# A transformer layer on TensorE: the router in four column quarters, z turns ahead of the value products, a shorter selection on VectorE, one sum moved to GpSimd

**Trace summary.** How to read it: one execution, slowest core, us unless ns; L and a number is a source line. 1 busy time by engine, 2 the same in 40 slices (tenths; PEclk the granted TensorE clock), 3 DMA queues, 4 the chain that set the end, 5 groups by cost and what they waited for, 6 DMA issues and landing times.

```text
span 2117.3 us, 49312 instructions
## 1 busy us (share of the span) xinstructions
PE 2072.4 (98%) x13404; PEld 1853.0 (88%) x13404; DVE 1933.7 (91%) x6548; ACT 1792.0 (85%) x4356; POOL 1117.1 (53%) x1553
## 2 busy tenths in 40 slices
PE   4999999999999999999999999999999999999998
PEld 2888888988988988988888898898898898889887
DVE  5899999999999999999999999999999999999975
ACT  3888888888888888888888888888888888888874
POOL 1355555555555555555555555555555555555542
PEclk8999999999999999999999999999999999999999
DMA  2488988998998998998899899899899899889977
GB/s 67 83 171 179 186 178 178 184 182 174 185 183 174 183 183 177 181 184 177 178 184 181 176 186 181 174 185 183 174 183 183 177 180 186 177 179 184 177 151 144
DMA packets 241031, 366.86 MB, mean 173 GB/s; under 512 B 27363, under 2 KB 159715, under 8 KB 224868
## 3 DMA queue, kind: packets, MB, share of 16 engines
q0 software_dynamic: 91008, 297.84, 73.3%
q1 hardware_dynamic: 149988, 68.63, 13.5%
HBM read 35.01 MB, written 33.55 MB: 32 GB/s over the span
## 4 chain that ended last, share of the span: by engine, by line
PE 97%; DVE 1%; ACT 1%; issue 1%; POOL 0%; DMA 0%; SPq 0%; POOLq 0%; DVEq 0%; ACTq 0%
PE psum L433 21%; PE psum L376 17%; PE psum L377 17%; PE psum L378 17%; PE psum L410 8%; PE psum L498 5%; PE psum L506 5%; PE psum L461 3%; PE psum L460 2%; POOL rstd L923 0%; PE psum L417 0%; ACT z L553 0%; DMA wout<-in_w_out_t 0%; DVE bn L695 0%; DVE weighted L836 0%
## 5 line engine op out<-in xcount | busy, mean ns | idle before, releaser
L433 PE MATMUL psum<-wvalue,squared 128*128 128x128 f32 x4096 | 520.9, 275 | 1.4 <-ACT squared L599 0.6
L836 DVE TENSOR_TENSOR weighted<-psum,gates 128x1024 f32<-128x1024 f32 x384 | 465.4, 1212 | 51.4 <-PE psum L378 36.0
L433 PEld LDWEIGHTS psum<-wvalue,squared 128*128 128x128 f32 x4096 | 498.1, 192 | 14.1 <-issue 2.4
L553 ACT ACTIVATE z<-t,shift,rstd 128x128 f32<-128x128 f32 x1024 | 424.1, 505 | 10.7 <-POOL shift L926 10.7
L376 PE MATMUL psum<-exp_hi,z_hi 128*128 128x512 f32 x1024 | 417.0, 407 | 1.0 <-DVE weighted L836 1.0
L882 POOL DMA_DIRECT2D weighted<-weighted x378 | 407.3, 1077 | 5.1 <-issue 5.1
L377 PE MATMUL psum<-exp_lo,z_hi 128*128 128x512 f32 x1024 | 406.3, 397 | 0.0
L378 PE MATMUL psum<-exp_hi,z_lo 128*128 128x512 f32 x1024 | 405.7, 396 | 0.0
L923 POOL TENSOR_TENSOR rstd<-var_eps,minus_half 128x12 f32<-128x12 f32 (+1 forms) x129 | 290.2, 2250 | 216.9 <-DVE var_eps L705 216.9
L594 ACT ACTIVATE relu<-psum 128x512 f32<-128x512 f32 x512 | 304.8, 596 | 16.1 <-PE psum L378 2.8
L599 ACT ACTIVATE squared<-relu 128x512 f32<-128x512 f32 x512 | 308.3, 631 | 0.0
(11 more groups left out here) (99 smaller groups left out, 4014.0 us busy)
## 6 DMA issues: line engine op xcount, KB each, us to landing
weighted<-weighted POOLq DMA_DIRECT2D x126, 1024.0 KB, 8.7
weighted<-weighted POOLq DMA_DIRECT2D x126, 512.0 KB, 6.1
x_in<-in_x SPq DMA_DIRECT2D x512, 64.0 KB, 3.1
t<-x_tok POOLq DMA_DIRECT2D x128, 256.0 KB, 5.8
out<-y_out SPq DMA_DIRECT2D x512, 64.0 KB, 1.6
weighted<-weighted POOLq DMA_DIRECT2D x126, 256.0 KB, 6.6
weighted<-x POOLq DMA_DIRECT2D x126, 256.0 KB, 3.7
raw_exp<-in_expert_w SPq DMA_DIRECT2D x1, 512.0 KB
```

The lines of the kernel that those rows point to most:

```text
L433: last = pe.matmul(value[:, t * C:(t + 1) * C], squared[:, j, t * P:(t + 1) * P], wvalue[:, j, :], start=(j == 0), stop=(j == HB - 1))
L553: last = act.activation(dst[:, t, :], src[:, t, :], ACT.Identity, bias=shift[:, row, t:t + 1], scale=rstd[:, row, t:t + 1])
L836: dve.tensor_tensor(weighted[:, q, :, t * C:(t + 1) * C], expert_pairs[t % PAIRS].rearrange("p (e c) -> p e c", e=E), gates[:, t, :].unsqu ...
```

**Starting point.**

- time, median of 3 (lowest, highest): 2118.8 us (2116.75, 2119.61)
- profiled execution: time, span: 2119.13 us, 2117.3 us
- granted clock of TensorE, mean: 0.995
- busy PE, PEld: 2072.4 us (98%), 1853.0 us (88%)
- busy DVE, ACT, POOL: 1933.7 us (91%), 1792.0 us (85%), 1117.1 us (53%)
- chain that ended last, by engine: PE 97%, DVE 1%, ACT 1%, issue 1%
- PE idle, all releasers: 41.5 us in 14 waits, of these 20.0 us in one wait and 27.5 us before L410 behind ACT L553
- DMA: queue of POOL, of the hardware queues: 73.3% and 13.5% of 16 engines' span

**Task.**

```python
x = x + 2 * conv(_ln_c(x))                  # out1 + out2: a per-token block, so both orientations agree
# conv, per token: t0 = _ln(t); y1 = _ln(t0); t1 = t0 + silu(y1) @ W_out.T
#   y2 = _ln(t1); wht = y2 @ W_whiten.T; k = square(relu(wht @ W_key.T))
#   t1 + sigmoid(wht @ W_recep.T) * (k @ W_value.T)
t = _to_tokens(x)
t = t + ffn(_ln_t(t))
# ffn, per token z of 128 channels, 8 experts, 2 chosen:
router_probs = softmax(z @ router_w + router_b)
top_p, top_i = top_k(router_probs, 2); top_p = top_p / sum(top_p)
expert_out = einsum('bnd,edc->bnec', z, expert_w) + expert_b
sum over the two of top_p * expert_out[top_i]
```

**Modification.** The router no longer takes tokens as weights. ScalarE makes a second copy of turned z3, in full float32 (z3_full); the router's weights, 8 columns filled with zeros to 32, are loaded into one 32-column quarter of TensorE's array after another, and each quarter streams 128 tokens in float32, four products in all, into four 32-partition quarters of one PSUM region. VectorE turns the result in 32 x 32 blocks to logits, in place of the sum of parts. The turns of z3 move to the front of the step and those of z2 come one value tile earlier. The selection of the two experts loses the index copy, one of two probability instructions and one of two comparisons. x1's sum goes from VectorE to GpSimd, which runs it in front of its wait for the quarters' transfer (the wait that precedes L903). Waits for z3_lo move from the router to the expert products.

```diff
         eps_rows = sb("eps_rows", [P, 4, TILES])
-        expert_ids = sb("expert_ids", [P, 2, E])
+        expert_ids = sb("expert_ids", [P, TILES * 2, E])
         g0_row = sb("g0_row", [P, C])
...
         full_exp = sb("full_exp", [P, E * C])
-        full_rout = sb("full_rout", [P, E])
+        full_rout = sb("full_rout", [P, BLOCK])
...
         z3 = sb("z3", [P, TILES, C])
+        z3_full = sb("z3_full", [P, TOKENS])
         z3_hi = sb("z3_hi", [P, TOKENS], F32R)
         z3_lo = sb("z3_lo", [P, TOKENS], F32R)
-        logits = sb("logits", [P, TILES, E])
+        logits = sb("logits", [P, TILES, BLOCK])
         top_logit = sb("top_logit", [P, TILES, 8])
         top_index = sb("top_index", [P, TILES, 8], U32)
-        top_id = sb("top_id", [P, TILES, 2])
-        logit_gap = sb("logit_gap", [P, TILES])
-        gap_tanh = sb("gap_tanh", [P, TILES])
+        logit_gap = sb("logit_gap", [P, TILES, 2])
+        gap_tanh = sb("gap_tanh", [P, TILES, 2])
         top_prob = sb("top_prob", [P, TILES, 2])
...
             return t.rearrange("p (j t a) -> p t j a", j=QUADS, t=TILES)
+
+        def tokens_of(t, j):
+
+            return t[:].rearrange("c (t j r) -> c j t r", t=TILES, j=QUADS)[:, j]
...
+                g = s - 4
+                if live(g):
+                    wait_for(pe, z3_ready, g)
+                    wait_for(pe, silu_ready, s - 2)
+                    turn(turn_b, lambda t: z3[:, t, :], z3_turned)
+
                 g = s - 3
...
-                    g = s - 4
-                    if t == Z3_TURN and live(g):
-                        wait_for(pe, z3_ready, g)
-                        wait_for(pe, silu_ready, s - 2)
-                        turn(turn_b, lambda t: z3[:, t, :], z3_turned)
-
                     g = s - 2
...
                 if live(g):
-                    wait_for(pe, z3_lo_ready, g)
+                    wait_for(pe, z3_full_ready, g)
                     if live(s - 5):
...
                         wait_for(pe, relu_ready, s - 3, HB)
-                    for t in range(TILES):
-
-                        tok, both_parts = slice(t * P, (t + 1) * P), hidden[1][:, t * 2 * E:(t + 1) * 2 * E]
-                        pe.matmul(both_parts, z3_hi[:, tok], rout_parts[:], start=True, stop=False)
-                        last = pe.matmul(both_parts[:, 0:E], z3_lo[:, tok], rout_parts[:, 0:E], start=False, stop=True)
+                    for j in range(QUADS):
+                        last = pe.matmul(hidden[1][j * BLOCK:(j + 1) * BLOCK, 0:P], full_rout[:], tokens_of(z3_full, j),
+                                         start=True, stop=True, tile_position=(0, j * BLOCK))
                     last.then_inc(router_done, 1)
...
                 if live(g):
+                    wait_for(pe, z3_lo_ready, g)
                     for c in range(CHUNKS):
...
                     act.activation(z3_hi[:], turn_b[:], ACT.Identity, bias=1.0).then_inc(z3_hi_ready, 1)
+                    wait_for(act, router_done, g - 1)
+                    act.activation(z3_full[:], turn_b[:], ACT.Identity, bias=1.0).then_inc(z3_full_ready, 1)
...
                     wait_for(dve, z3_hi_ready, s - 4)
+                    wait_for(dve, z3_full_ready, s - 4)
                     dve.scalar_tensor_tensor(z3_lo[:], turn_b[:], 1.0, z3_hi[:].bitcast(F32), ALU.add, ALU.subtract
...
                 if live(s - 4):
-                    parts = hidden[1][:, 0:TILES * 2 * E].rearrange("p (t h e) -> p t e h", t=TILES, h=2)
                     wait_for(dve, router_done, s - 4)
-                    dve.tensor_reduce(logits[:], parts, mybir.AxisListType.X, ALU.add).then_inc(logits_ready, 1)
-
-                if live(s - 3):
-                    dve.wait_ge(gated_kv_ready, count(s - 3))
-                    wait_for(dve, carried_ready, s - 3, 16)
-                    wait_for(dve, y_sum_ready, s - 7, 16)
-                    dve.tensor_tensor(x1[:, (q - 3) % UNROLL], tiled(gated_kv), t1[:, (q - 3) % UNROLL], ALU.add).then_inc(x1_ready, 1)
+                    dve.transpose(logits[:].rearrange("p t e -> p (t e)"), hidden[1][:, 0:P]).then_inc(logits_ready, 1)
...
                     for t in range(TILES):
-                        last = dve.max(top_logit[:, t, :], logits[:, t, :])
+                        last = dve.max(top_logit[:, t, :], logits[:, t, 0:E])
                     last.then_inc(top_logit_ready, 1)
...
                     dve.wait_ge(top_logit_ready, count(s - 4))
-                    dve.tensor_tensor(logit_gap[:], top_logit[:, :, 1], top_logit[:, :, 0], ALU.subtract).then_inc(logit_gap_ready, 1)
+                    dve.tensor_tensor(logit_gap[:], top_logit[:, :, 0:2], top_logit[:, :, 1::-1], ALU.subtract).then_inc(logit_gap_ready, 1)
                 if live(s - 3):
...
                     for t in range(TILES):
-                        last = dve.max_index(top_index[:, t, :], top_logit[:, t, :], logits[:, t, :])
+                        last = dve.max_index(top_index[:, t, :], top_logit[:, t, :], logits[:, t, 0:E])
                     last.then_inc(top_index_ready, 1)
...
                     dve.wait_ge(top_index_ready, count(s - 4))
-                    dve.tensor_copy(top_id[:], top_index[:, :, 0:2]).then_inc(top_id_ready, 1)
+                    dve.tensor_tensor(one_hot[:].rearrange("p t j e -> p (t j) e"), expert_ids[:],
+                                      top_index[:, :, 0:2].unsqueeze(3).to_broadcast([P, TILES, 2, E]), ALU.is_equal).then_inc(one_hot_ready, 1)
                     wait_for(dve, gap_tanh_ready, s - 4)
-                    dve.tensor_scalar(top_prob[:, :, 0], gap_tanh[:], -0.5, 0.5, ALU.mult, ALU.add)
-                    dve.tensor_scalar(top_prob[:, :, 1], gap_tanh[:], 0.5, 0.5, ALU.mult, ALU.add).then_inc(top_prob_ready, 1)
-                    dve.wait_ge(top_id_ready, count(s - 4))
-                    for j in range(2):
-                        last = dve.tensor_tensor(one_hot[:, :, j, :], expert_ids[:, 0:1, :].to_broadcast([P, TILES, E]),
-                                                 top_id[:, :, j:j + 1].to_broadcast([P, TILES, E]), ALU.is_equal)
-                    last.then_inc(one_hot_ready, 1)
+                    dve.tensor_scalar(top_prob[:], gap_tanh[:], 0.5, 0.5, ALU.mult, ALU.add).then_inc(top_prob_ready, 1)
...
                 pool.memset(eps_rows[:, row, :], eps)
+            pool.memset(full_rout[:], 0.0)
             pool.memset(minus_half[:], -0.5).then_inc(constants_ready, 1)
...
                     add_halves((q - 5) % UNROLL, 4, halves_added)
+
+                if live(s - 3):
+                    pool.wait_ge(gated_kv_ready, count(s - 3))
+                    wait_for(pool, carried_ready, s - 3, 16)
+                    wait_for(pool, y_sum_ready, s - 7, 16)
+                    pool.tensor_tensor(x1[:, (q - 3) % UNROLL], tiled(gated_kv), t1[:, (q - 3) % UNROLL], ALU.add).then_inc(x1_ready, 1)
```

More of the change, by code:

```diff
@@ L49 @@
 X, T0, T1, X1 = range(4)
-Z3_TURN, Z2_TURN = 0, 1
+Z2_TURN = 0
 SCALAR_TILE = 1
@@ L139, in metaformer_layer @@
         exp_lo = sb("exp_lo", [P, E * C], F32R)
-        rout_parts = sb("rout_parts", [P, 2 * E], F32R)
         whiten = sb("whiten", [P, C])
@@ L214, in metaformer_layer @@
             sem(n) for n in ("x_tok_ready", "z1_ready", "silu_ready", "z2_ready", "z2_hi_ready"))
-        z2_full_ready = sem("z2_full_ready")
+        z2_full_ready, z3_full_ready = sem("z2_full_ready"), sem("z3_full_ready")
         relu_ready, squared_ready = sem("relu_ready"), sem("squared_ready")
@@ L227, in metaformer_layer @@
         logits_ready = sem("logits_ready")
-        top_logit_ready, top_index_ready, logit_gap_ready, top_id_ready, top_prob_ready, one_hot_ready, one_hot_weighted, gates_ready = (
-            sem(n) for n in ("top_logit_ready", "top_index_ready", "logit_gap_ready", "top_id_ready", "top_prob_ready",
+        top_logit_ready, top_index_ready, logit_gap_ready, top_prob_ready, one_hot_ready, one_hot_weighted, gates_ready = (
+            sem(n) for n in ("top_logit_ready", "top_index_ready", "logit_gap_ready", "top_prob_ready",
                              "one_hot_ready", "one_hot_weighted", "gates_ready"))
@@ L678, in prepare_mix @@
                     dve.tensor_tensor(full_exp[:, part], means[:], raw_exp[:, part], ALU.add)
-                dve.tensor_tensor(full_rout[:], rout_means, raw_rout[:], ALU.add).then_inc(full_ready, 1)
+                dve.tensor_tensor(full_rout[:, 0:E], rout_means, raw_rout[:], ALU.add).then_inc(full_ready, 1)
             def prepare_experts():
@@ L684, in prepare_experts @@
                 dve.wait_ge(weights_split, 1)
-                dve.tensor_copy(exp_hi[:], full_exp[:])
-                dve.tensor_copy(rout_parts[:, 0:E], full_rout[:]).then_inc(weights_hi_ready, 1)
+                dve.tensor_copy(exp_hi[:], full_exp[:]).then_inc(weights_hi_ready, 1)
                 dve.wait_ge(weights_hi_ready, 2)
-                dve.tensor_tensor(exp_lo[:], full_exp[:], exp_hi[:].bitcast(F32), ALU.subtract)
```

(3 more changed lines are left out.)

**Forecast.** TensorE was taken to bound the stage; the router, 0.91 us before, was put at 0.46 us, so a step wins 0.45 us, 58 us in all over 128 steps, with nothing added elsewhere: 2061 us, range 2032 to 2108.

**After the run.** Change in run time: -2.4%.

The changed kernel takes 2067.1 us (median of 4 runs, 2066.4 to 2071.8) against 2118.9 us before: a ratio of 0.976, 95% interval 0.9745 to 0.9779, so 51.8 us less. The profiled execution has a span of 2065.7 us and a granted clock of 0.994 (0.995 before).

What follows compares the result with a forecast made beforehand.

Steps and rivals of the forecast that it cites:

- The router was taken at 0.46 us: TensorE's router, 0.91 us a step before: taken between 0.9 and 0.22 us, so a step wins 0.45 us, 58 us in all.
- the 0.69 us of the lower bound: TensorE's router: if all four column quarters overlap, two passes remain, 0.22 us, and a step wins 0.69 us, 88 us in all.
- A step repeats 128 times: TensorE's step: whatever it loses or gains counts 128-fold in the total time.
- 2.38 times for three column tiles: Skill's figure for three 32-column tiles side by side, 512 columns; as an estimate, router 0.38 us and time 2050 us.
- The moved turns cost the same: TensorE's turns of z3 and z2, moved earlier in the step, were claimed to cost what they cost before.
- ScalarE's second copy fits its idle time: ScalarE: the added second copy was claimed to fit into time in which ScalarE idles.
- VectorE's relief lies beside the path: VectorE loses x1's 0.69 us and some small instructions, all claimed to lie beside TensorE's path.
- The logits had 0.79 us of slack: Second key product's wait for the logits, the closest new wait: 0.79 us of slack, barely enough for the full gain.
- The way to slower: GpSimd's x1 at 1.4 us delays dependent transfers; a loop of steps 0.3 us longer would give 2157 us; slower 0.09.
- their slack would absorb it: Transfers that depend on each other, behind x1 on GpSimd: their slack was expected to absorb the slide.

**Why the prediction held.**

The prediction was that TensorE bounds the step, that a shorter router is worth its saving 128-fold, and that the time would be 2061 us (2032 to 2108). Measured were 2067.1 us, 51.8 less than 2118.9. The main cause is that router: with the old router alone put back, the time was 2124.1 us, and with nothing but the new router added to the kernel before, 2080.4 us.

- *The router was taken at 0.46 us, called the middle between no overlap (0.9 us) and full overlap (0.22 us).* The middle of these two is 0.56 us, which would have made the sum 0.35 us a step, 45 us in all and 2074 us. With 0.46 the sum came out: 0.45 us a step was forecast, and 0.438 measured (15.985 to 15.547 us). That is luck, for a slip in the working stood in for a cost that the prediction had not counted, and the overlap is not a middle one. The four quarters overlap fully: a second set of the four products cost 0.22 us a step, which is the lower bound, and all four in one quarter took 0.99 us instead of 0.36 and the kernel 2146.9 us. What keeps the saving below the 0.69 us of the lower bound is a fixed part: 0.14 us behind the passes, in which TensorE starts nothing, and a way in of 0.21 us from the last value product to the router, 0.16 more than before and 0.10 more than one value product follows another by; shorter key and expert products gave 0.04 back. The Trainium skill ("TensorEngine Tiling (Array Packing)", Key Properties) says that changing the tiling mode, not just the tile, drains TensorE; the trace agrees, since the weight loads idle 0.20 us in a middle step ahead of the turn behind the router, and nearly never did before.
- *A step repeats 128 times.* Right: 128 times 0.438 us is 56 us. The 51.8 us measured are less because two steps near the end are long where one was before, which costs about 4.3 us (see the last section).
- *By the Trainium skill's 2.38 times for three column tiles ("TensorE: Matmul & The Clock Gate", Why this matters for your kernels) the estimate was a router of 0.38 us and 2050 us.* Here four tiles of 128 float32 columns gave 0.99 / 0.36 = 2.8 times, with leaving the form in both stretches. The stretch came near the estimate, at 0.36 us, and the time did not, because the longer way in lies outside the stretch.
- *"The moved turns cost the same ... ScalarE's second copy fits its idle time."* With the new router alone the copy does fit: ScalarE still waits 0.16 us for z2's turn behind it. The moved turns cost nothing in the steady steps: with the old router put back and the turns forward a step took 15.98 us, as before. Both are true, and yet this step left out what the turns' move is good for. z1, the normalised tile that TensorE turns behind the router, comes after z2's rounding on ScalarE, and so its finish hangs on where TensorE puts z2's turn. In the kernel before, z1 was done at 1012.81 (the row below, 1011.17 + 1.64) and its turn began at 1013.10, 0.29 us to spare, less than the 0.55 us by which the router got shorter. So with the turns at their old places z1's turn began 0.50 us behind the router's start instead of 0.36, the step was 15.71 us, and the kernel took 2080.4 us (new router alone) or 2086.2 us (whole change but for the turns). The turns' move wins nothing by itself; it lets the last 0.16 us a step of the router's saving through, which is 20 us over 128 steps. ScalarE, timeline of the kernel before:

```profile
1011.17 1.64 ACT L553 ACTIVATE z<-t,shift,rstd 128x128 f32<-128x128 f32 x4
```

- *VectorE's relief lies beside the path.* Right: with x1 back on VectorE the kernel took 2066.1 us, and with VectorE relieved by 70 us of busy time but the old router 2124.1 us.
- *The logits had 0.79 us of slack.* Right: TensorE waits for them in no steady step. In the changed kernel they are done at 1004.24 (1003.93 + 0.31) and the second key product starts at 1004.65, so 0.41 us are left.
- *The way to slower, x1 on GpSimd at 1.4 us ahead of the transfers that depend on each other; their slack would absorb it.* x1 took 1.28 us, near that, and the transfer behind it did slide: it is issued 3.11 us behind the router's start, 2.01 before. No loop of steps got longer: with x1 back on VectorE the kernel took 2066.1 us against 2067.1. The slack lay in GpSimd's wait for VectorE's variance, 153.3 us in all before and 7.3 now. The wait for the earlier transfer vanished too (375.0 to 5.1 us), but only because a wait of 402.7 us for gated_kv stands ahead of it now; the wait for the next transfer rose from 9.4 to 13.4 us.

The rest of the change cost 5.4 us with the old router (2124.1 against 2118.7 us). That appeared in two steps near the end and not in the others, so no row of a middle step could have shown it.

**What to carry to other kernels.**

Products with few weight columns, here 8 filled up to 32, can stand side by side in TensorE's array: splitting the streamed tokens over four column quarters made eight passes cost two (0.22 us instead of 0.85, the fixed part taken off both), but entering and leaving the form cost 0.24 us each time. A second set of four in the same place cost 0.22 us and no second entry, so collect such products in one place. When the bounding engine's step is shortened, look at each neighbour's finish within that step: here ScalarE's z1 came too late for a third of the saving until the transpose that it hangs on was moved forward. Work moved off an engine that is 91% busy changed nothing, because another engine set the step.

**What the runs showed that was not expected.**

Where the looped part of the program gives way to the steps written out at its end, single steps are longer, by more than the moved work can explain. From router to router the steps there are, before, 15.95, 20.34, 15.95 us; with the old router and the rest of the change 19.18 and 21.98 in a row; with the new router alone 18.99 once; with the turns back 20.07 and 20.91; in the changed kernel 20.05 and 19.77. The excess over a steady step is 4.4 us before and 8.7 after, and the difference of 5 to 6 us between kernels with equal steps lies there. In the changed kernel VectorE stands still there once, and ScalarE once, behind nothing that the list of waits names. VectorE:

```profile
1958.40 0.76 DVE L696 BATCH_NORM_STATS2 bn<-t 128x6 f32<-128x256 f32 x2 [5.83 <-issue]
```

Every kernel has as many long steps as it has such standstills of 3 us or more: one (ScalarE, 3.2 to 5.7 us) before, with the new router alone and with x1 back on VectorE; two in the others (VectorE 4.8 to 5.9, ScalarE 3.4 to 5.6). The trace holds a hint at what they wait for. The queues that the page lists as "instruction" (q8 and q14) move nothing in the changed kernel from 200 to 1940 us. Then a transfer on q8 ends at 1957.94 and VectorE goes on at 1958.40; one on q14 ends at 1971.88 and ScalarE goes on at 1973.05. In the other runs VectorE goes on 0.4 to 0.5 us behind such a transfer, ScalarE mostly 1.2. So the engines may be waiting for the code of the written-out steps; no run varied it, and it is not shown. TensorE's granted clock adds to it: around the end of idle times of 2.2 and 2.8 us it fell to the lower level (1.2 GHz) for 3.4 us in each of the changed kernel's two long steps (0.91 on average over either), while in the long step before, with 3.2 us idle, it stayed at 1.00.

With x1 back on VectorE the first of the two steps is 16.32 us and VectorE's standstill is missing, yet the total is only 1.0 us lower (1.9 in the profiled executions): what follows the last router took 1.5 us more there.
